# A recurrence with a mixture of experts behind it: expert passes from slot 6 on, and other filler

## What was changed

Passes start in slot 6 in place of slot 7; a slot with a projection piece has four passes and 128 columns of filler (384 in the last chunk's turn) in place of six passes and none; slot 0 has 512 columns of filler in place of 640; the filler of slot 6 goes from 704 to 256 columns and that of slot 31 from 384 to 256. The GELU slots go from 12, 16, 20 to 11, 15, 20. One `keep_busy` of 256 columns is added ahead of the first steps. Chunk 0's filler stays.

```diff
--- before.py
+++ after.py
@@ -27,9 +27,15 @@
 LAST = NCH - 1
 S_MASK = 2
 S_HM = S_MASK + 2
-S_MM = S_HM + 3
-ROOM = 6
+S_MM = S_HM + 2
 HALF = E // 2
+
+
+
+QUARTERS = 4
+S_XP, S_XC = (9, 15, 21, 27), 29
+S_XP0, S_XC0 = (19, 23, 27, 30), 31
+ROOM = [0 if s < S_MM else 4 if s in S_XP else 6 for s in range(C)]
 
 BIAS = (None, None)
 PASSES = [(layer, k, *what) for layer in range(2) for k in range(KB)
@@ -39,21 +45,16 @@
 
 
 def passes_behind(s):
-    return PASSES[max(0, (s - S_MM) * ROOM):max(0, (s - S_MM + 1) * ROOM)]
+    return PASSES[sum(ROOM[:s]):sum(ROOM[:s + 1])]
 
 
 def slot_of(which):
-    return S_MM + PASSES.index(which) // ROOM
+    return next(s for s in range(C) if which in passes_behind(s))
 
 
 S_GELU = [slot_of((0, k, *BIAS)) + 1 for k in range(KB)]
 S_STORE = 2
 
-
-
-QUARTERS = 4
-S_XP, S_XC = (9, 15, 21, 27), 29
-S_XP0, S_XC0 = (19, 23, 27, 30), 31
 S_IDENT = 2
 PIECE = 256
 PIECES = E * H // PIECE
@@ -65,10 +66,10 @@
     if c == 0:
         return 448 if s in S_XP0 else 576 if s < C // 2 else 704
     if s < S_MM:
-        return (640, 704, 384, 448, 640, 704, 704)[s]
-    if s == C - 1:
-        return 384
-    return 0 if s in S_XP and c < LAST else 256
+        return (512, 704, 384, 448, 640, 704)[s]
+    if s in S_XP:
+        return 128 if c < LAST else 384
+    return 256
 
 
 FILL_ROUTING, FILL_MASKING = 2048, 512
@@ -77,7 +78,7 @@
 S_B = S_W2 + PIECES
 
 assert S_B + 2 < C
-assert slot_of(PASSES[-1]) < C
+assert sum(ROOM) == len(PASSES)
 assert S_GELU[KB - 1] + 2 < slot_of((1, KB - 1, 0, 0))
 
 
@@ -615,6 +616,7 @@
             pe.wait_ge(idents_cast, 1)
             pe.wait_ge(wh_low_ready, 1)
             pe.wait_ge(wh_split, 1)
+            keep_busy(mask, 2 * D)
 
             for s in range(C):
                 if s:
```

## What the kernel has to compute

```python
def step(h, xt):                      # B = 2 sequences, D = 128, T = 512 steps
    h_new = jnp.tanh(xt + h @ Wh)
    return (h_new, h_new)
xp = jnp.einsum('bld,de->ble', x, Wx)
_, hs = jax.lax.scan(step, h0, jnp.swapaxes(xp, 0, 1))
# for each token of hs: one expert of 8, picked by argmax(hs @ Wr + br)
h = jax.nn.gelu(jnp.einsum('bsd,edh->bseh', hs, W1) + b1, approximate=False)   # hidden 384
y = jnp.einsum('bseh,ehd->bsed', h, W2) + b2
out = x + jnp.einsum('bsed,bse->bsd', y, onehot)
```

## Where the time went without the edit

| what | value |
|---|---|
| median of 3 runs | 340.09 us (339.19 to 340.10) |
| the profiled execution: its own time | 339.65 us |
| its span in the profile | 337.5 us |
| TensorE busy | 328.3 us (97%) |
| ScalarE busy | 212.2 us (63%) |
| VectorE busy | 170.1 us (50%) |
| granted TensorE clock | 1.00 of full speed in every stretch |
| start of the state of step 0, and of the last step | 4.43 us, 327.27 us |
| TensorE idle ahead of step 1's first product | 0.53 us |

### Profiler output for the unedited kernel

The page is one execution under the profiler, slowest core; times in us unless marked ns, Lnnn a source line. Parts: engine busy times, 40 slices in busy tenths (PEclk is TensorE's granted clock), DMA queues, the critical chain, the costliest instruction groups (busy, mean ns, idle before and its releaser), DMA issues.

```text
span 337.5 us, 15290 instructions
## 1 busy us (share of the span) xinstructions
PE 328.3 (97%) x5965; PEld 263.0 (78%) x5965; DVE 170.1 (50%) x1439; ACT 212.2 (63%) x1713; POOL 1.1 (0%) x15
## 2 busy tenths in 40 slices
PE   5999999999999999999999999999999999999996
PEld 4777878788787887878778787887878778787775
DVE  2775545354554535545354454545445354464544
ACT  5996666566666656566565666666666665666642
POOL 1000000000000000000000000000000000000000
PEclk9999999999999999999999999999999999999999
DMA  7500000000000000000000000000000000000000
GB/s 265 222 2 3 3 6 5 2 7 3 6 5 7 2 2 8 4 6 4 2 8 3 7 2 7 3 4 7 2 7 5 2 7 3 6 5 7 2 2 12
DMA packets 4391, 5.57 MB, mean 16 GB/s; under 512 B 2656, under 2 KB 2912, under 8 KB 4320
## 3 DMA queue, kind: packets, MB, share of 16 engines
q1 hardware_dynamic: 4176, 4.53, 4.0%
q10 hardware_dynamic: 144, 0.07, 0.1%
HBM read 4.07 MB, written 0.52 MB: 14 GB/s over the span
## 4 chain that ended last, share of the span: by engine, by line
PE 97%; issue 1%; DMA 1%; ACT 1%; DVE 0%
PE early L522 21%; PE mask L533 20%; PE pre L510 17%; PE z L559 11%; PE y L569 11%; PE early L517 5%; PE pre L505 4%; PE pre L533 3%; PE mask L590 1%; PE z L581 1%; DMA head_x_sb<-in_head_x_dram 1%; PE z L590 1%; PE z L541 1%; PE z L601 0%; PE pre L611 0%
## 5 line engine op out<-in xcount | busy, mean ns | idle before, releaser
L281 ACT ACTIVATE hi<-early 128x2 f16<-128x2 f32 x511 | 88.0, 172 | 115.2 <-PE early L522 113.2
L367 DVE CUSTOM_DVE_ANT_0 lo<-state,hi 128x2 f16<-128x2 f32 x512 | 81.6, 159 | 152.1 <-ACT state L275 125.4
L533 PE MATMUL mask<-Wh_pair,Wh_low 128*128 128x256 f16 (+3 forms) x611 | 130.7, 269 | 0.0
L510 PE MATMUL pre<-hi,Wh_pair 128*128 128x2 f16 x1022 | 96.2, 163 | 0.0
L522 PE MATMUL early<-head,Wh_pair 128*128 128x2 f16 x510 | 89.3, 175 | 2.1
L510 PE MATMUL pre<-lo,Wh_low 128*128 128x2 f16 x511 | 89.6, 175 | 0.0
L517 PE MATMUL early<-xp,ident_up 128*128 128x2 f16 x511 | 88.9, 174 | 0.7 <-ACT xp L291 0.5
L277 ACT ACTIVATE head<-pre 128x2 f16<-128x2 f32 x511 | 86.6, 170 | 0.0
L275 ACT ACTIVATE state<-pre 128x2 f32<-128x2 f32 x512 | 80.7, 158 | 1.0 <-PE pre L613 1.0
L522 PEld LDWEIGHTS early<-head,Wh_pair 128*128 128x128 f16 x510 | 49.2, 97 | 33.7
L517 PEld LDWEIGHTS early<-xp,ident_up 128*128 128x128 bf16 x511 | 49.3, 96 | 25.2 <-issue 0.6
(11 more groups left out here) (84 smaller groups left out, 282.3 us busy)
## 6 DMA issues: line engine op xcount, KB each, us to landing
W_sb<-in_W_dram SPq DMA_DIRECT2D x3, 512.0 KB, 5.6
W_sb<-in_W_dram SPq DMA_DIRECT2D x6, 256.0 KB, 6.8
out_dram<-y_sb SPq DMA_DIRECT2D x16, 32.0 KB, 1.5
x_sb<-in_xT_dram SPq DMA_DIRECT2D x1, 480.0 KB, 7.6
b_sb<-in_bias_dram SPq DMA_DIRECT2D x1, 256.0 KB, 7.8
head_x_sb<-in_head_x_dram SPq DMA_DIRECT2D x1, 96.0 KB, 2.3
head_h_sb<-in_head_h_dram ACTq DMA_DIRECT2D x1, 65.0 KB, 2.2
small_sb<-in_small_dram SPq DMA_DIRECT2D x1, 8.0 KB, 7.5
```

What stands on the lines that cost most here:

```text
L281: nc.scalar.activation(columns(hi, q, s), early[:, 0, :], ACT.Tanh, scale=1 / PRE).then_inc(e_ready, 1)
L367: return nc.vector.tensor_tensor_reduce(out=out, in0=v, in1=v_hi, scale=UP, scalar=0.0, op0=ALU.subtract, op1=ALU.max, accum_out=extreme[: ...
L510: return nc.tensor.matmul(columns(pre, q, s), weights, state_part, start=False, stop=True, skip_group_check=True)
L533: nc.tensor.matmul(bank[:, 2 * N:2 * N + n], Wh_low[:, :], stream[:, 0:n], start=True, stop=True)
```

## Expected

The recurrence, not TensorE's total work, was taken to bound the kernel. Slot 0's 0.7 us, other terms zero, off runs of 339.2 to 340.1 (profiled 339.65) gave about 339.0 to 339.4; point 339.1 us, range 338.3 to 340.2.

## On the chip

About level: a run takes 0.28% less time than it did.

The changed kernel takes 339.05 us (median of 8 runs, 338.22 to 339.39), the kernel before 340.05 us (median of 8, 339.19 to 340.15). The ratio is 0.9972, 95% interval 0.9961 to 0.9983: faster by 0.95 us (0.6 to 1.3). The profiled execution of after is its fastest run, 338.22 us, so its span (336.1 against 337.5 us) shows more than the typical gain.

A forecast was written before the change was run, and what follows sets the result against it.

The forecast's parts named there:

- The recurrence bounds the ordinary slots: Mid-chunk slots: the recurrence takes 0.63 us per step; passes and filler fit if TensorE reaches the next first product early enough.
- Slot 0 is too long: Slot 0 of chunks 1 to 15: 0.45 us of filler delays the next step; 128 columns fewer save 0.7 us.
- Projection slots: Slots with a projection piece: two 64-column passes give way to 128 columns of filler, so 0.64 us as before.
- The filler at the start: Kernel start: the new 256 columns fall into TensorE's 0.53 us of idle time before step 1; zero.
- Slot 6, the last chunk behind the last step: Slot 6: 384 + 256 columns replace 704, neither bounding, zero; last chunk's products behind the last step keep their order, zero.
- The rival: Slot 15: moved GELU meets a projection piece, delaying 15 chunks by 0.14 us each, 341.5 us; slower by over 0.3%: 0.05.

## Review

### Why the prediction was right, and its two small misses

The forecast was 339.1 us, in 338.3 to 340.2; measured were 339.05 us, from 340.05. The main cause is the one that was forecast: slot 0, the first of each chunk's 32, had 640 columns of filler behind its three routing products, and they made TensorE late for the next step's products; with 512 it isn't, and about 0.7 of the gain of 1 us comes from there. That the time came out within 0.05 us is in part luck: the working has one term, 0.7 us, which from the median before (340.09) gives 339.4; the point was put lower with the 339.65 of the profiled execution in view, and two terms put at zero brought another 0.28 us, which nothing in the working stood for.

- *The recurrence bounds the ordinary slots at 0.63 us, passes and filler fit in.* Right: outside slots 0, 1, those of the projection and those right behind them the mean interval between states is 0.628 us before and after, with TensorE shown 97% busy in both.
- *Slot 0 is too long because its filler holds up the next step; 128 columns fewer give 15 x 0.045 = 0.7 us.* Right, and the main cause of the result: slot 0 fell from 0.671 to 0.630 us and slot 1 from 0.632 to 0.628, 0.69 us in 15 chunks. With the filler of slot 0 alone cut to 512 columns in the kernel before, it took 338.81 us against 339.8 (0.9971, the whole change 0.9972); with everything changed but this, 339.34 us (0.9986). With 896 columns in slot 0 of the old kernel it took 1.5 us more, slot 0 at 0.780 us, 0.109 for 256 columns, which is 2.4 GHz. With 384 columns in the changed kernel it took 339.01 us, slot 0 at 0.629: no further gain, since the product that adds VectorE's low part starts 0.42 us behind the state with 512 and with 384 columns alike, and 0.48 us with 640. Of the 53 ns taken out of slot 0, 42 came off it, because the last few lie below the length of the recurrence; another 4 came off slot 1.
- *Projection slots: as many columns as before, hence no change.* A small miss. These slots went from 0.6380 to 0.6354 us; in four more kernels, run on one chip, they took 0.6382 in the two with the old arrangement of the passes and 0.6354 in the two with the new one. That is about 0.17 us in 60 slots, and 0.04 more in the slots behind them. The columns are equal in number, but their order isn't. The forecast took the 0.64 us as given; the traces show TensorE late there too, the step's last product 0.439 us behind the state before and 0.435 after, against 0.414 in ordinary slots. With the fp32 products right ahead, the next step's second product starts 39 ns behind its first; with filler in between, 28 ns (its first starts 7 ns later). Why fp32 products ahead do that is not shown.
- *The filler at the start falls into idle time: zero.* A small miss of the other sort: it took no time and gave 0.07 us. Step 1's first product started 0.06 us behind the copy it waits for, with filler ahead of it, and 0.14 us without; the four other kernels split the same way (state 0 to state 1 in 0.74 us in the two with it, 0.81 in the two without). With the filler TensorE had been idle for 0.21 us in place of 0.53, the product before was fp16 in place of fp32, and three waits stood ahead of the filler that otherwise stand right ahead of step 1; which of these counts is not shown.
- *Slot 6, the last chunk behind the last step: zero.* Right: slot 6 takes 0.628 us in both, and from the last state to the issue of the last store it is 7.81 and 7.80 us.
- *The rival: the GELU in slot 15 meets the projection piece and delays the recurrence by 0.14 us a chunk, 341.5 us.* It didn't happen: slot 15 takes 0.638 us before and 0.636 after, like the other three projection slots.

Slot 0 can only hold up the next step because TensorE takes products in the order of issue. The Trainium skill, page "TensorE: Matmul & The Clock Gate", section "Step-by-step: what each phase is for", states that products stay in program order while weight loads are pulled ahead. The trace agrees: in the old slot 0 the load of the next step's first weights started at 166.64 us, while the filler (166.41 to 166.86) was still running, and their product started at 166.69, after the filler's last product had started (166.64).

The sum that was forecast was 0.7 us. With the two misses it comes to 0.69 + 0.17 + 0.04 + 0.07 = 0.97 us, against 0.95 us (0.6 to 1.3) by the ratio of the runs.

### What to carry to other kernels

Where a recurrence sets the time, TensorE's busy share (97% before and after) doesn't tell whether filler costs anything; compare the interval of each kind of slot with that of the ordinary ones. Here filler was free as long as the next step's last product still waited for its data, and beyond that 256 columns cost 0.109 us, in every repetition of the slot. How much fits depends on what else the slot holds: 704 columns in a slot with nothing else, but in slot 0, behind three routing products, about 540 (an estimate: 640 columns were 42 ns above the floor, which is 100 columns at 2.4 GHz). Equal columns in another order are not quite equal, and averages over all repetitions (3 ns of 638) show what a single reading at 0.01 us hides.

### What the runs showed of the hardware that was not expected

TensorE ran at 1.2 GHz for the first microseconds although the page of the profile gives a granted clock of 1.00 there. Timeline of the kernel before, two consecutive slots of chunk 0, each with the same 576 columns of filler:

```profile
9.51 0.64 PE L533 MATMUL mask<-Wh_pair,Wh_low 128*128 128x256 f16 x3
...
10.15 0.41 PE L533 MATMUL mask<-Wh_pair,Wh_low 128*128 128x256 f16 x3
```

and of the kernel after:

```profile
10.70 0.64 PE L534 MATMUL mask<-Wh_pair,Wh_low 128*128 128x256 f16 x3
...
11.33 0.41 PE L534 MATMUL mask<-Wh_pair,Wh_low 128*128 128x256 f16 x3
```

The same filler takes 0.64 us up to one slot and 0.41 from the next on; 0.23 us over 576 columns is 0.40 ns per column, and the difference between 1.2 and 2.4 GHz, 1 / 1.2 - 1 / 2.4, is 0.42. The filler that was added at the start did not bring this forward: the first slot whose filler took 0.41 us began its filler at 10.15 us before and at 11.33 after, and in the four other kernels at 8.77 and 10.15 us without the filler at the start and at 10.79 and 12.04 with it. Kernels with the same start differ by over 1 us in this, and what sets the moment is not shown.

Profiles of kernels with the same ordinary slots also differ by 1 ns in them: 0.6280 and 0.6277 us in the kernels before and after, 0.6291 us in all four others, which over 329 slots is 0.4 us. That is as large as the smaller parts of this change, so such parts are best compared among kernels of one chip, as the four were.
